# A graph attention kernel: q, k and v of the edge rows from half-precision halves instead of fp32

## The diff under test

The gathered rows are split into a half-precision high part (ScalarE, `e_split`) and a half-precision remainder (VectorE, `e_rest`), two batches before their products. Both parts are turned, and a product is the sum of three half-precision products: high with high, high with low, low with high. The weights are scaled by 32 and split once, at the start; the factor is taken back where the products are evicted, and the factor of q is applied in the exponential. `htr` holds 1,024 half-precision elements for each partition where it held 512 of fp32. The state kept for the last row is loaded into the room of `hc`.

```diff
@@ -84,7 +84,7 @@
             return [sem(f"{name}{u}") for u in range(2)]
 
 
-        wqkv = sb("wqkv", [P, KT, 3 * D + 1])
+        wqkv_s = sb("wqkv_s", [P, 2, KT, 3 * D + 1], f16)
         woe = sb("woe", [P, KT, D + 1])
         wvoe = sb("wvoe", [P, KT, D + 2])
         w1s = sb("w1s", [P, 2, KT, HID], f16)
...
@@ -97,6 +97,7 @@
         bias_o = sb("bias_o", [64, D + 1], f16)
         ones_h = sb("ones_h", [64, P], f16)
         ident = sb("ident", [P, P])
+        ident_f = sb("ident_f", [P, P], f16)
         ident_h = sb("ident_h", [P, P], bf16)
         iota = sb("iota", [P, LC], i16)
         digits = sb("digits", [P, 16])
...
@@ -220,13 +221,16 @@
         bias_df = more_at[0:BR, 0:G * (D + 2)].rearrange("p (k n) -> p k n", k=G)
         bias_qkf = more_at[0:64, 1300:1300 + 2 * D]
         bias_of = more_at[0:64, 1820:1820 + D + 1]
+        wqkv = ub[:, :, :, :].rearrange("p a b c -> p (a b c)")[:, 0:KT * (3 * D + 1)]\
+            .rearrange("p (k n) -> p k n", k=KT)
 
 
         mid = room("mid")
         hr = mid(P, 2, B, RW)
         hc = mid(P, 2, B, RW)
         cc = mid(P, 2, B, 4)
-        htr = mid(P, 2, 2 * D)
+        halves = mid(P, 2, 2, 2, B, D, dt=f16, each=2)
+        htr = mid(P, 2, 4 * D, dt=f16, each=2)
         PW = 5 * D + 4
         pc = mid(P, 2 * B, PW)
         prod = mid(P, B, 2 * D)
...
@@ -261,7 +265,7 @@
         sidx = mid(P, 2, B, dt=i32)
         hidx = mid(P, 2, dt=i32)
 
-        head = mid(P, SW)
+        head = hc[:, :, :, :].rearrange("p a b c -> p (a b c)")[:, 0:SW]
         facc = mid(P, D)
         fdm = head[:, B * D:].rearrange("p (s h k) -> p s h k", s=2, h=HEADS)
         m_tail = mid(P, HEADS)
...
@@ -662,6 +670,7 @@
                 pool.wait_ge(e_sp[u], groups * 16 + 16)
                 pool.wait_ge(e_in[u], groups * 128 + 128)
             pool.wait_ge(e_xr, groups * 2 + 1)
+            pool.wait_ge(e_lo, groups * 2 + 2)
             pool.sem_inc(aside, 1)
             pool.indirect_dma_start(hr[:, 0, 0, :], None, hx_t, IDX(ap=fix_i[:, 0:1], axis=0),
                                     bounds_check=table_end, oob_is_err=False).then_inc(x_in, 16)
...
@@ -757,6 +766,7 @@
             act.activation(bias_o[:, :], bias_of[:, :], ACT.Copy).then_inc(bias_hi, 1)
             act.wait_ge(wo_ready, 1)
             act.activation(bias_qk[:, :], bias_qkf[:, :], ACT.Copy).then_inc(bias_hi, 1)
+            act.activation(wqkv_s[:, 0, :, :], wqkv[:, :, :], ACT.Copy, scale=WS).then_inc(bias_hi, 1)
 
 
             def d_dev(j, u, nt_=G):
...
@@ -835,17 +845,23 @@
             groups = act.value_load(ctl[0:1, 2:3], min_val=1, max_val=LC // 8 - 2)
             act.wait_ge(e_clear, 1)
 
+            def e_split(at, u):
+                act.wait_ge(e_in[u], at)
+                for side, t in enumerate((hr, hc)):
+                    last_ = act.activation(halves[:, u, side, 0, :, :], t[:, u, :, 0:D], ACT.Copy)
+                last_.then_inc(e_hi, 1)
+
             def e_turned(n, k):
                 act.wait_ge(e_tp, n + 1)
                 act.wait_ge(e_pj, n * 3 + 3)
-                act.activation(htr[:, k % 2, :], tp_ps[k % 2][:, :], ACT.Copy).then_inc(e_ht, 1)
+                act.activation(htr[:, k % 2, :], tp_ps[k % 2][:, :].bitcast(f16), ACT.Copy).then_inc(e_ht, 1)
 
             def e_part(n, u, k, s, first=False):
                 ps, a, w = ((half[0], 0, 2 * D), (half[2], 2 * D, 2 * D), (half[1], 4 * D, D + 1))[s]
                 if not first:
                     act.wait_ge(e_v, n - 3)
                 act.wait_ge(e_pj, n * 3 + (7 + s))
-                act.activation(pc[:, 4 * u + k, a:a + w], ps[:, 0:w], ACT.Copy).then_inc(e_ev, 1)
+                act.activation(pc[:, 4 * u + k, a:a + w], ps[:, 0:w], ACT.Copy, scale=1 / WS).then_inc(e_ev, 1)
 
             def e_x(n, u, first=False):
 
...
@@ -877,6 +893,8 @@
                                            bias=shift_e[:, k:k + 1], scale=gain_e[:, k:k + 1])
                 last_.then_inc(e_u, 1)
 
+            for u in range(2):
+                e_split(128, u)
             for k in range(B):
                 e_turned(k, k)
                 for s in range(3):
...
@@
             def e_exp(b):
                 act.wait_ge(e_s1, b + 1)
-                act.activation(ex5[:, :, :, 1:B + 1], args[:, :, :, :], ACT.Exp).then_inc(e_ex, 1)
+                act.activation(ex5[:, :, :, 1:B + 1], args[:, :, :, :], ACT.Exp, scale=SCALE).then_inc(e_ex, 1)
...
@@ -899,6 +917,7 @@
                     for s in range(3):
                         e_part(n + 5, v, 1, s)
                     e_turned(n + 6, 2)
+                    e_split(i * 128 + 256, u)
                     for s in range(3):
                         e_part(n + 6, v, 2, s)
                     e_dev(b, v)
...
@@ -1082,26 +1103,33 @@
             pe.wait_ge(e_clear, 1)
 
             def turn_rows(slot, u, k, side):
-                for c in range(KT):
-                    a = (side * KT + c) * P
-                    last_ = pe.transpose(tp_ps[slot][:, a:a + P], (hr, hc)[side][:, u, k, c * P:(c + 1) * P],
-                                         ident[:, :])
+                for p in range(2):
+                    for c in range(KT):
+                        a = ((p * 2 + side) * KT + c) * P
+                        last_ = pe.transpose(tp_ps[slot][:, :].bitcast(f16)[:, a:a + P],
+                                             halves[:, u, side, p, k, c * P:(c + 1) * P], ident_f[:, :])
                 return last_
 
-            def e_turn(n, i, u, k):
+            def e_turn(n, b, u, k):
                 if k == 0:
-                    pe.wait_ge(e_in[u], i * 128 + 128)
+                    pe.wait_ge(e_lo, b + 1)
                 pe.wait_ge(e_ht, n + 1)
                 turn_rows(k % 2, u, k, 0)
                 turn_rows(k % 2, u, k, 1).then_inc(e_tp, 1)
 
             def product(ps, slot, side, a, b, bias):
-                lhs = [htr[:, slot, (side * KT + c) * P:(side * KT + c + 1) * P] for c in range(KT)]
-                pe.matmul(ps[:, 0:b - a], lhs[0], wqkv[:, 0, a:b], start=True, stop=False)
-                if bias is not None:
-                    pe.matmul(ps[:, 0:bias[1] - bias[0]], ones_h[:, :], bias_qk[:, bias[0]:bias[1]],
-                              start=False, stop=False)
-                return pe.matmul(ps[:, 0:b - a], lhs[1], wqkv[:, 1, a:b], start=False, stop=True)
+                def lhs(p, c):
+                    at = ((p * 2 + side) * KT + c) * P
+                    return htr[:, slot, at:at + P]
+
+                ps = ps[:, 0:b - a]
+                steps = [(c, p, q) for c in range(KT) for p, q in ((0, 0), (0, 1), (1, 0))]
+                for k, (c, p, q) in enumerate(steps):
+                    last_ = pe.matmul(ps, lhs(p, c), wqkv_s[:, q, c, a:b], start=(k == 0), stop=(k == len(steps) - 1))
+                    if k == 0 and bias is not None:
+                        pe.matmul(ps[:, 0:bias[1] - bias[0]], ones_h[:, :], bias_qk[:, bias[0]:bias[1]],
+                                  start=False, stop=False)
+                return last_
 
             def e_proj(n, k):
                 pe.wait_ge(e_ht, n + 3)
...
@@ -1142,9 +1170,9 @@
                     e_turn_out(n, m, 0)
                     for k in range(B):
                         if k < B - 1:
-                            e_turn(n + (5 + k), i + u, 1 - u, k + 1)
+                            e_turn(n + (5 + k), None, 1 - u, k + 1)
                         else:
-                            e_turn(n + 8, i + 1, u, 0)
+                            e_turn(n + 8, i * 2 + (u + 2), u, 0)
                         e_proj(n + (4 + k), k)
                         if k < 2:
                             e_out(n, m, 2 * k)
...
@@ -1409,8 +1438,7 @@
 
             dve.wait_ge(w_in, 192)
             dve.tensor_reduce(wsum, wrs[:, :], AX, ALU.add)
-            dve.tensor_scalar(wqkv[:, :, 0:D], wqkv[:, :, 0:D], SCALE, None, ALU.mult)
-            dve.tensor_scalar(bias_qkf[:, 0:D], bias_qkf[:, 0:D], SCALE, None, ALU.mult)
+            dve.tensor_scalar(bias_qkf[:, :], bias_qkf[:, :], WS, None, ALU.mult)
             dve.memset(bv_row[:, :], 0.0)
             dve.memset(bo_row[:, D:D + 2], 0.0)
             dve.drain()
...
@@ -1504,7 +1533,8 @@
             rank_pass(1, P)
 
 
-            dve.wait_ge(bias_hi, 3)
+            dve.wait_ge(bias_hi, 4)
+            dve.scalar_tensor_tensor(wqkv_s[:, 1, :, :], wqkv[:, :, :], WS, wqkv_s[:, 0, :, :], ALU.mult, ALU.subtract)
             for part_f, part_h in ((bias_of[32:64], bias_o[32:64]), (bias_qkf[32:64], bias_qk[32:64])):
                 dve.tensor_tensor(part_h, part_f, part_h, ALU.subtract)
             for r0, r1 in ((32, 64), (64, BR)):
...
@@ -1698,6 +1728,13 @@
             def over_heads(t):
                 return t.unsqueeze(2).to_broadcast([P, HEADS, HD])
 
+            def e_rest(b, u):
+                dve.wait_ge(e_hi, b + 1)
+                for side, t in enumerate((hr, hc)):
```

(36 more changed lines are left out.)

## The program it belongs to

```python
x = x + gnn(layernorm(x), src, dst, ...)       # attention over the edges, 8 heads of 32
x = x + ffn(layernorm(x), ...)                 # the highest-scored rows only

# gnn
q = (h @ Wq + bq).reshape(n, 8, 32) * 32 ** -0.5
k = (h @ Wk + bk).reshape(n, 8, 32)
v = (h @ Wv + bv).reshape(n, 8, 32)
s = einsum('ehd,ehd->eh', q[row], k[col])
p = exp(s - segment_max(s, row)[row])
attn = p / segment_sum(p, row)[row]
out = segment_sum(attn[:, :, None] * v[col], row).reshape(n, 256) @ Wo + bo
```

## Where the time went without the edit

| | |
|---|---|
| time, median of 3 runs | 3407.77 us (3401.25 to 3419.76) |
| the profiled execution | 3406.62 us |
| its span | 3404.9 us |
| PE, DVE, ACT, POOL busy | 80%, 65%, 45%, 49% of the span |
| PE, DVE, ACT, POOL busy, 1600 to 1800 us (edge stage) | 176.23, 112.87, 94.94, 103.41 us |
| granted TensorE clock, 1600 to 1800 us | 0.93 |
| the same, whole span | 0.897 |

### Its profile

One profiled execution on the slowest core, in us unless ns is written; L12 is line 12 of the kernel. 1 busy time (PEld: TensorE's weight loads), 2 busy tenths in 40 slices (PEclk: granted clock), 3 DMA queues, 4 the chain that ended last, 5 costly groups with the idle time before them and its releaser, 6 DMA issues.

```text
span 3404.9 us, 51973 instructions
## 1 busy us (share of the span) xinstructions
PE 2708.8 (80%) x13592; PEld 1646.7 (48%) x13592; DVE 2211.5 (65%) x7164; ACT 1546.6 (45%) x2993; POOL 1670.3 (49%) x1929
## 2 busy tenths in 40 slices
PE   0688477786868488888988887117999999999998
PEld 0122365564656244444444443014666666666666
DVE  7999798898888165565655654473555555555554
ACT  0000487585868244444444443004555555555553
POOL 2677471573720364555545554105555555555553
PEclk9766699897989799999999998558999999999999
DMA  1100276474756111111111110001111111111111
GB/s 59 32 1 3 95 242 237 155 238 168 236 177 227 57 40 35 47 38 43 42 37 44 38 34 17 30 0 37 49 50 48 49 49 50 48 48 47 49 50 38
DMA packets 155518, 253.76 MB, mean 75 GB/s; under 512 B 59392, under 2 KB 112196, under 8 KB 155466
## 3 DMA queue, kind: packets, MB, share of 16 engines
q1 hardware_dynamic: 87208, 158.45, 13.5%
q0 software_dynamic: 63840, 91.29, 10.1%
q10 hardware_dynamic: 4418, 3.42, 0.3%
HBM read 113.60 MB, written 162.11 MB: 81 GB/s over the span
## 4 chain that ended last, share of the span: by engine, by line
PE 62%; issue 10%; DVE 10%; ACT 9%; POOL 6%; DVEq 2%; POOLq 1%; DMA 0%; ACTq 0%; SPq 0%
PE half L1198 23%; PE half L1104 9%; PE half L1100 8%; PE sort_ps L1198 7%; PE half L1033 4%; POOL list L581 4%; ACT space L794 3%; PE sort_ps L1117 2%; PE half L1102 2%; ACT space L769 2%; PE sort_ps L1115 1%; DVE space L1552 1%; DVE space L1523 1%; PE tp_ps L1207 1%; ACT space L876 1%
## 5 line engine op out<-in xcount | busy, mean ns | idle before, releaser
L581 POOL DMA_INDIRECT list<-pay_blk,idx_blk x440 | 475.1, 1080 | 192.0 <-issue 98.6
L1033 PE MATMUL half<-wvoe,space 128*128 128x258 f32 x1564 | 444.6, 411 | 129.0 <-ACT space L783 95.3
L1198 PE MATMUL half<-w2s,space 128*128 128x256 f16 x4704 | 536.7, 273 | 0.0
L1198 PEld LDWEIGHTS half<-w2s,space 128*128 128x128 f16 x4704 | 460.3, 98 | 62.4
L1100 PE MATMUL half<-wqkv,space 128*128 128x512 f32 (+1 forms) x652 | 321.4, 577 | 105.5 <-ACT space L841 105.0
L1033 PEld LDWEIGHTS half<-wvoe,space 128*128 128x128 f32 x1564 | 284.7, 203 | 202.2 <-DVE space L1546 87.2
L848 ACT ACTIVATE space<-half 128x512 f32<-128x512 f32 x324 | 170.2, 525 | 451.8 <-PE half L1104 451.8
L1104 PE MATMUL half<-wqkv,space 128*128 128x512 f32 (+1 forms) x652 | 334.0, 596 | 0.0
L695 POOL DMA_INDIRECT out<-space x196 | 195.3, 997 | 226.6 <-DVE space L2112 181.8
L1198 PE MATMUL half<-space,w1s 128*128 128x512 f16 x1176 | 275.2, 384 | 6.6 <-DVE space L2092 3.9
L623 POOL DMA_INDIRECT space<-hx_t,space x224 | 232.8, 1039 | 89.2 <-issue 89.2
(11 more groups left out here) (489 smaller groups left out, 5059.4 us busy)
## 6 DMA issues: line engine op xcount, KB each, us to landing
hx_t<-space SPq DMA_DIRECT2D x78, 650.0 KB
space<-in_x SPq DMA_DIRECT2D x78, 640.0 KB
out<-space SPq DMA_DIRECT2D x78, 640.0 KB
list<-pay_blk,idx_blk POOLq DMA_INDIRECT x440
out<-space POOLq DMA_INDIRECT x308, 2.4
space<-hx_t,space POOLq DMA_INDIRECT x224, 2.8
space<-out,space POOLq DMA_INDIRECT x196, 2.8
space<-norm_t,space POOLq DMA_INDIRECT x196, 2.4
```

The source lines that it names most:

```text
L581: pool.indirect_dma_start(lists[k % 2], IDX(ap=idx_blk[0:n, u, c:c + 1], axis=0), pay_blk[0:n, u, c:c + 1], None, bounds_check=list_end, o ...
L1033: pe.matmul(ps, ht[:, u, k, c * P:(c + 1) * P], wvoe[:, c, :], start=(c == 0), stop=False)
L1198: last_ = pe.matmul(ps, lhs(a), rhs(b), start=(n == 0), stop=(n == len(steps) - 1))
```

## Expected

The prediction took TensorE to bound the edge stage: 4 us saved in each of 27 batches, 108 us, less 5 us of costs, gave 3408 - 103 = 3305 us. It predicted 3,308 us, range 3,262 to 3,358.

## Measured

Change in run time: -3.1%.

| | before | changed |
|---|---|---|
| time, median | 3411.52 us (3401.25 to 3419.76, 4 runs) | 3308.23 us (3304.92 to 3309.77, 4 runs) |
| ratio, 95% interval | | 0.9688 (0.9668 to 0.9708) |
| profiled execution | 3406.62 us | 3309.77 us, span 3308.0 us |
| granted TensorE clock, whole span | 0.897 | 0.893 |

The account below looks back on a forecast made before the run.

Parts of the forecast that it names:

- TensorE bounds the stage before: Edge stage, 1,240 to 2,130 us: TensorE bounds a 35.3 us batch, waiting 4.0 us; VectorE waits 6.2 us for evictions.
- Products 5.2 to 3.8 us, transposes 0.2 us dearer: Edge stage, each row set: TensorE's products shorten, eight half-precision transposes cost more; net 1.2 us less, 5 us a batch.
- TensorE's waits grow by about 1 us a round: Edge stage: VectorE's added subtractions, 2.5 us a batch, precede statistics that ScalarE's square root needs before the fourth turned copy.
- VectorE's own round of 31.6 us, some other waits in it, would hold the round at about 31.3 us: Edge stage: 35.3 - 6.2 + 2.5 = 31.6 us, part of it other waits; round ends near 31.3 us, 4 us saved.
- 5 us for splitting the weights and for longer first and last steps: Outside the steady batches: splitting weights and longer first and last steps cost 5 us, set against 108 us saved.
- The way to the other side, additions in series and a lower clock: Edge stage: additions in series with turned copies, less TensorE clock; 36 us a batch, kernel about 3,430 us; slower 0.03.

## Looking back

### Why the prediction was right

The change made the kernel 103 us faster, 3411.5 to 3308.2 us. The forecast's sum also took 103 us off, which gave 3305 us from the 3408 us known then, and the forecast was set at 3308 us. The main cause is the one it named: in the edge stage TensorE's products of one row set of 128 edges fell from 5.2 to 4.0 us, so a round of four fell from 35.3 to 30.8 us. With only the rows' splits into high and low halves added and the fp32 products kept, the kernel took 3424.5 us, 12 us more than before. So products and transposes on halves are worth 116 us, with the longer turned copy in it (ScalarE's copy of the transposed rows, now 1,024 half-precision elements where it was 512 of fp32). That the 103 us came out to the microsecond is partly luck, as terms were off both ways.

- *TensorE bounds the stage before.* Right. Work added to ScalarE and VectorE alone left its wait at 60.3 us against 61.2 us in 550 us. The stage was placed at 1,240 to 2,130 us; the trace has its products and evictions from 1163 to 2107 us, with 26 rounds between, where the forecast counted 27.
- *Products 5.2 to 3.8 us, transposes 0.2 us dearer.* 5.2 to 4.0 us, and the transposes 0.44 to 0.45 us. The sum, 1.2 us a row set, holds; the two parts were each 0.2 us off. The Trainium skill, FP8 and Floating Point Precision, section TensorE Precision Notes, says that a true fp32 product is four passes through the array. The trace agrees: 0.86 us for a 512-wide fp32 product over 128 rows, 0.21 us for a half-precision one. The sum of three half-precision products takes three such passes.
- *TensorE's waits grow by about 1 us a round.* The size is right: idle time went from 3.9 to 4.9 us. The reason given, VectorE coming later to the statistics and so to the square root ahead of the fourth turned copy, is not what the runs show: in 600 us TensorE waited 0.2 us for VectorE, and the square root 0.4 us. It is the longer turned copy, in two places a round. With the copy done on 512 words, 587 ns instead of 1012 ns, the longest of these waits went from 2.6 back to 2.2 us and the kernel took 3285.3 us, so this one term costs 23 us. The Trainium skill, VectorE: DVE Perf Modes, section The TRN2 errata, has a tip for VectorE, to reinterpret bf16 data as INT32 so that a copy has half the elements; the like of it paid here on ScalarE.
- *VectorE's own round of 31.6 us, some other waits in it, would hold the round at about 31.3 us.* Wrong as a bound. The round is 30.8 us, and VectorE still waits 51.5/19.5 = 2.6 us in it for evictions, so its own round, reckoned the same way, is near 28.1 us. The forecast took the eviction wait off 35.3 us and kept the others, but one of those, 47.0/17 = 2.8 us for the square root, fell to nearly nothing. Before and changed, 1400 to 2000 us:

```profile
L1810 DVE RECIPROCAL space<-space 128x4 f32<-128x4 f32 x17 | 3.1, 180 | 47.0 <-ACT space L870 47.0
```

```profile
L1847 DVE RECIPROCAL space<-space 128x4 f32<-128x4 f32 x19 | 3.4, 180 | 1.4
```

  The square root started 5.0 us behind the end of VectorE's statistics and now starts 1.0 us behind it. The error was 0.5 us a round; saved were 4.5 us and not 4.
- *5 us for splitting the weights and for longer first and last steps.* Mis-sized. The first q, k product came 15 us later after the first gather. Ten of them are ScalarE waiting for the second batch's gather before it copies the first turned rows out; with that split moved behind the second row set the kernel took 3297.6 us, 10.6 us less. The rest is the first batch's own split and subtraction. Another 11 us passed ahead of the edge stage in the traces of the two kernels, but the start of that stage varies by 10 us among variants with the same code ahead of it, and the kernel before alone spreads over 18 us.
- *The way to the other side, additions in series and a lower clock.* Neither came. The granted clock in the stage was 0.93 and is 0.94, and the copies hid but for the turned one.

What the forecast did not see is how little room is left. With a fourth half-precision product added (low with low) the kernel took 3430.6 us, 122 us more; with only two of the three it took 3301.2 us, 7 us less, though 4.3 us of work a round were gone. There the clock fell from 0.94 to 0.84 and ate 2.5 us a round, and TensorE waited 1.7 us a round for VectorE's subtraction. With two products and without VectorE's subtraction it took 3264.5 us, a round of 29.1 us, and the chain of work that ended last in the edge stage ran through GpSimd, which issues the gathers and scatters and by the trace waited for no other engine there. The same holds with three products and the shorter copy, at 30.0 us a round. The forecast did not count GpSimd's round. In the changed kernel GpSimd waits only 34.9/17 = 2.1 us of its 30.7 us. So TensorE, the VectorE and ScalarE work ahead of its waits, and GpSimd are now nearly level.

### What to carry to other kernels

Price a product change by its passes on the engine that bounds the stage, then look at each other engine's order of work: an addition costs only where it stands between the last release and the wait that ends last, here one copy in two places a round. When a second engine's own round is estimated as the period less its waits, take off each wait that the change will shorten, not only the largest, and do it for every engine: GpSimd, 49% busy over the kernel before, was the next to set the round. And a prefetch one batch deeper should not be put ahead of the first batch's own work in the steps before the loop.

### What the runs showed of the hardware

- Taking work off TensorE can be answered by its clock. With a third of the product passes left out the granted clock in the stage went from 0.94 to 0.84 (it has two levels, 1.2 and 2.4 GHz), and of 4.3 us only 1.8 us of busy time went. In the changed kernel a stretch with part of it at the lower level follows the wait for the first turned copy of a round: 1645 to 1651 us has 0.72, behind 2.4 us of idle TensorE, and the 10 us after it have 1.00.
- ScalarE's copy out of PSUM goes by elements, not bytes: 1012 ns for 1,024 half-precision elements, 587 ns for the same bytes as 512 words.
- Eight half-precision 128 x 128 transposes take 0.45 us, four fp32 ones 0.44 us.
